# A four-layer graph network on one core: the part ahead of the edge loop laid out anew

## The chip, the core and the metric

The kernel runs on one core of a Trainium2 chip. Four engines share its work: TensorE (PE in the profile; its weight loads are PEld), VectorE (DVE), ScalarE (ACT) and GpSimd (POOL). SyncE (SP) issues most of the DMA transfers. The engines run their own instruction lists in order and wait for each other by semaphores. The metric is the time of one execution in microseconds (us).

## The reference

There are 128 nodes with 512 features and 4096 edges (src, dst). Four residual layers follow each other; `h` is relu(layernorm(x)) each time, and `x` becomes `x + layer(h)`:

```python
# layer 0: a transformer block; attention only along edges (and to oneself)
adj[src, dst] = True; adj[i, i] = True
q, k, v = split(layer_norm(h) @ w_in.T + b_in, 3)            # 8 heads of 64
attn = softmax(q @ k.T / 8 + where(adj, 0, -1e9))
h1 = h + (attn @ v) @ w_out.T + b_out
y  = h1 + relu(layer_norm(h1) @ w1.T + b1) @ w2.T + b2       # 512 -> 2048 -> 512
# layer 1: edge messages
r = edge_attr_8; r = 1.679 * silu(r @ W / sqrt(rows)) three times   # 8 -> 64 -> 64 -> 64
tpw = r @ W_mlp4 / 8                                         # per edge 4 weights of 128
x0, x1 = node features times W_up0, W_up1
messages from x0[src], x1[src], tpw and edge_attr_4; summed per dst; times W_out0, W_out1
# layer 2: (h + sum of neighbours) through 512 -> 1024 -> 512
# layer 3: 512 -> 64 -> 512, then plus the sum of neighbours
```

## The kernel before

Edges lie in 32 chunks of 128, one edge per partition. Gathers and sums per node are matmuls with one-hot matrices. A float32 matmul goes to TensorE as two instructions; where speed matters, a factor is split into a high and a low part of type float32r, which take one instruction each.

**The work ahead of the edge loop** (span 0 to 91 us) is two strands mixed on the same engines. Strand one is layer 0: LayerNorm (L550 to L582), queries and keys (L901), counts of edges per node pair from one-hots `ohs` and `ohd` (L909), scores (L916), softmax on DVE and ACT (L664 to L678, L434), values (L924), transposed probabilities (L932), attention output (L942), projection (L949), second LayerNorm, and the MLP (L983 up, L965 to L967 down, 16 blocks). Strand two is the edge network of layer 1: three small layers (`radial`, L854 and L858), a split of the result into `stk` (L425, L426 on ACT, L640, L643 on DVE), and per chunk two matmuls with the split weights `w4hi`, `w4lo` into one of the PSUM banks 4 to 7 (`paths`, L870, L871), which ACT (or DVE for a few chunks) copies to `tpw` (L406). The constants `T_V ... T_LIFT` say which chunks PE makes between which steps of layer 0. A chunk's bank is used again once it was copied (`taken`).

**One-hots.** DVE and POOL make `ohs` and `ohd` in bfloat16 for the counts (L618, L331). After the attention, DVE and POOL make the dst one-hots a second time, in float32r, as `oh` for the edge loop (L683, L347), since `oh` lies in the memory of the weights `wv` and `wout`. POOL also makes the 32 gather one-hots `gsel` (L354), 28 ahead of the loop and four in it.

**DMA.** SP's list is in order: x, indices, columns, w4, wqk, wv, brow, wout and small weights at once; then after the edge network (its input and hidden values lie in the memory of `w1`) the four parts of `w1`; after the counts (`ohs` and `ohd` lie in the memory of `w2`) the four parts of `w2`; after queries and keys the first half of the src row `src_i`; after the fourth up block the second half.

**Into the loop.** After the MLP, DVE adds the residual (L569), takes statistics, and asks POOL for the root (`root(4)`, L323). POOL reaches that request after 16 `oh` and 28 `gsel`:

```python
pool.wait_ge(proj_mm, 1)
for c in range(OH_DVE, EC):            # 16 oh, L347
    ...
pool.wait_ge(in_srow[0], 16)
for c in range(EC // 2):               # 16 gsel, L354
    select(c)
pool.wait_ge(in_srow[1], 16)
for c in range(EC // 2, SEL_FIRST):    # 12 gsel
    select(c)
root(4)
```

DVE needs the root for `nscale` (L738), then makes `xup_hi` and `xup_lo` (L741, L742), and the loop's first gather waits for these. The loop (`gather`, `scatter`, `messages`) and all behind it are the same before and after, but for what POOL and DVE do beside its first turns.

Of the kernel before, what the change touches and what calls it, by code (L numbers as in the profile page):

```python
# [6 lines left out]
D = 512  # L7
DB = D // 128
E = 4096
EC = E // 128  # L10
SB = 4
# [19 lines left out]
T_V, T_SOFT, T_ATTN, T_PROJ, T_NORM2, T_MLP, T_NORM3, T_LIFT = 4, 8, 9, 11, 19, 21, 26, 28  # L31
POOL_OH = 10
OH_DVE = 16
SEL_FIRST = 28
# [4 lines left out]
LAG = 3  # L39

# [6 lines left out]
def gnn_stack(nc, x_d, cols_d, idx_d, srow_d, feat_d, wm23_d, w4_d, brow_d, b31_d,  # L47
# [5 lines left out]
    with ctx:  # L53
# [21 lines left out]
        o_wv = cursor[0]  # L75
        wv = sb("wv", [128, DB, D], f32)
        wout = sb("wout", [128, DB, D], f32)


        oh = at("oh", o_wv, [128, EC, 128], f32r)  # L80
        o_w1 = cursor[0]
        w1 = sb("w1", [128, 4, DB, 512], f32)
        o_w2 = cursor[0]
# [21 lines left out]
        w2_hi = [at(f"w2_hi{i}", o_tpw + (22 + i) * chunk_bytes, [128, D], f32r) for i in range(4)]  # L105
# [24 lines left out]
        feat_wm1 = at("feat_wm1", o_w1, [2 * RB, SB * HALF + 128], f32)  # L130
        hid = [at(f"hid{i}", o_w1 + 4 * (SB * HALF + 128) + i * 4 * SB * HALF, [128, SB, HALF], f32) for i in range(2)]

        ohs = at("ohs", o_w2, [128, EC, 128], bf16)
        ohd = at("ohd", o_w2 + EC * 256, [128, EC, 128], bf16)
# [61 lines left out]
        def sem(name):  # L196
# [33 lines left out]
        gsel_ready, oh_ready, oh_dve, ysel_ready = sem("gsel_ready"), sem("oh_ready"), sem("oh_dve"), sem("ysel_ready")  # L230
# [15 lines left out]
        by_dve = (1, 2, 26)  # L246


        y0_on_the_way = tuple(c for c in by_dve if c >= T_MLP)
        y0_by_pool = tuple(c for c in range(T_MLP, EC) if c not in by_dve)[:Y0_POOL]  # L250
        y0_early, y0_late = (tuple(c for c in cs if c not in by_dve + y0_by_pool)
                             for cs in (range(T_MLP, T_LIFT + 2), range(T_LIFT + 2, EC)))

        def taken(c):

            n = sum(1 for k in by_dve if k <= c)
            return (tpw_dve, n) if c in by_dve else (tpw_act, c + 1 - n)
# [13 lines left out]
        def _(sp):  # L271
            sp.dma_start(xs[:, :], x_d).then_inc(in_x, 16)
            sp.dma_start(idx_i[:, :, :], idx_d).then_inc(in_idx, 16)
            sp.dma_start(cols[:, :], cols_d).then_inc(in_cols, 16)
            sp.dma_start(w4[:, :], w4_d).then_inc(in_w4, 16)
            sp.dma_start(wqk[:, :, :], wqk_d).then_inc(in_wqk, 16)
            sp.dma_start(wv[:, :, :], wv_d).then_inc(in_wv, 16)
            sp.dma_start(brow[:, :, :], brow_d.partition_broadcast(128)).then_inc(in_brow, 16)
            sp.dma_start(wout[:, :, :], wout_d).then_inc(in_wout, 16)
            sp.dma_start(wup[:, :, :], wup_d).then_inc(in_small, 16)  # L280
# [4 lines left out]
            sp.wait_ge(rad_mm, 12)  # L285
            sp.wait_ge(split_ready, 2 * SB)
            for j in range(4):
                sp.dma_start(w1[:, j, :, :], w1_d[:, j, :, :]).then_inc(in_w1[j], 16)
            sp.wait_ge(counts_mm, 1)
            for j in range(4):  # L290
                sp.dma_start(w2[:, 4 * j:4 * j + 4, :], w2_d[:, 4 * j:4 * j + 4, :]).then_inc(in_w2[j], 16)
            sp.wait_ge(qk_mm, 2)
            sp.dma_start(src_i[0][:, :], srow_d[0:E // 2].partition_broadcast(128)).then_inc(in_srow[0], 16)
            sp.wait_ge(up_mm, 4)
# [14 lines left out]
        def _(pool):  # L309
# [20 lines left out]
            for c in range(EC - POOL_OH, EC):  # L330
                pool.tensor_scalar(ohd[:, c, :], iota_row[:, :], end_f[:, 1, c:c + 1], None,  # L331
                                   ALU.is_equal).then_inc(onehots_pool, 1)

            pool.wait_ge(h_ready, 1)
# [5 lines left out]

            pool.wait_ge(xr_ready, 1)
            pool.wait_ge(hb_ready, 2)
            pool.tensor_tensor(xs[:, :], xs[:, :], xr[:, :], ALU.add).then_inc(hb_ready, 1)

            pool.wait_ge(proj_mm, 1)
            for c in range(OH_DVE, EC):
                pool.tensor_scalar(oh[:, c, :], iota_row[:, :], end_f[:, 1, c:c + 1], None,  # L347
                                   ALU.is_equal).then_inc(oh_ready, 1)
# [8 lines left out]
            pool.wait_ge(in_srow[0], 16)  # L357
            for c in range(EC // 2):
                select(c)
            pool.wait_ge(in_srow[1], 16)  # L360
            for c in range(EC // 2, SEL_FIRST):
                select(c)
            root(4)

            for c in y0_by_pool:
                pool.wait_ge(*taken(c))
                pool.tensor_scalar(tpw[:, c, 128:384], tpw[:, c, 128:384], cols[:, C_Y + 4 * c:C_Y + 4 * c + 1], None,
                                   ALU.mult).then_inc(y0_pool, 1)
            for c in range(EC):
# [5 lines left out]

                if SEL_FIRST + c < EC:
                    select(SEL_FIRST + c)
# [12 lines left out]
        def _(act):  # L390
# [4 lines left out]
            def radial(layer):  # L395
                for s in range(SB):
# [5 lines left out]
            def tpw_out(cs):  # L402
                for c in cs:
                    if c not in by_dve:
                        act.wait_ge(tpw_mm, c + 1)
                        act.activation(tpw[:, c, :], P[4 + c % 4][:, :], ACT.Copy,  # L406
                                       scale=PATH_SCALE).then_inc(tpw_act, 1)

# [7 lines left out]
            radial(0)  # L416
# [119 lines left out]
        def _(dve):  # L536
# [644 lines left out]
```

## Time and profile before

| | us |
|---|---|
| median of 3 runs | 184.85 (181.71 to 184.92) |
| the profiled execution: its time | 184.67 |
| the profiled execution: its span, first to last instruction | 182.9 |
| PE busy | 170.1 (93%) |
| DVE busy | 139.6 (76%) |
| ACT busy | 119.4 (65%) |
| POOL busy | 102.4 (56%) |

The span is what the rows below divide; 1.8 us of the profiled execution lie around it. Matmuls are pipelined and a busy PE also holds time in which it runs at half clock, so its share is an upper bound.

### The profile page before, as it was taken

The numbers are of one execution on the slowest core, as the hardware profiler recorded it, in microseconds if no ns is written. First come the engines' busy times: TensorE is split into PE (matmuls) and PEld (weight loads), VectorE is DVE, ScalarE is ACT, GpSimd is POOL, SyncE is SP. The second block draws the span as 40 slices with busy tenths as digits, with TensorE's granted clock in tenths as the row PEclk, the third lists the DMA queues.
The fourth block names the chain that finished last, engine by engine and source line by source line (L and its number), as shares of the span: only waits on it lengthen the run. The fifth ranks groups of instructions, "written<-read, shape, count | busy, mean of one in ns | idle before, by whom it ended". The sixth has DMA issues, their size and how long they took to land.

```text
span 182.9 us, 2961 instructions
## 1 busy us (share of the span) xinstructions
PE 170.1 (93%) x937; PEld 129.2 (71%) x939; DVE 139.6 (76%) x408; ACT 119.4 (65%) x308; POOL 102.4 (56%) x116
## 2 busy tenths in 40 slices
PE   7999994999999999999479999999999998799994
PEld 2444894857568999998247677777777776589962
DVE  0699998755476998875599999989898936797451
ACT  2266880348269877748489799999999941177200
POOL 2279200000059999999969877767767670380010
PEclk9969998589999999999999999999999999999999
DMA  6999203999960410000000000289200000000001
GB/s 129 434 408 405 67 4 84 426 428 425 421 285 0 161 73 0 2 0 4 0 0 2 0 0 0 47 360 426 90 0 4 0 0 0 0 5 2 0 0 57
DMA packets 4013, 21.72 MB, mean 119 GB/s; under 512 B 717, under 2 KB 1485, under 8 KB 2062
## 3 DMA queue, kind: packets, MB, share of 16 engines
q1 hardware_dynamic: 3822, 21.26, 29.7%
q10 hardware_dynamic: 176, 0.27, 0.5%
q8 instruction: 7, 0.11, 0.2%
q14 instruction: 8, 0.07, 0.1%
HBM read 21.27 MB, written 0.26 MB: 118 GB/s over the span
## 4 chain that ended last, share of the span: by engine, by line
PE 39%; POOL 27%; issue 19%; DVE 10%; DMA 2%; ACT 1%; POOLq 0%; DVEq 0%
POOL gsel L354 11%; PE bank L1022 10%; POOL oh L347 8%; PE bank L1032 4%; PE bank L1029 4%; PE bank L1024 3%; POOL ohd L331 3%; PE bank L1013 3%; PE bank L1014 3%; PE bank L1083 2%; DMA xs<-in_x 2%; POOL rstd L323 2%; PE bank L876 2%; DVE tpw L600 2%; POOL ac_lo L373 1%
## 5 line engine op out<-in xcount | busy, mean ns | idle before, releaser
L373 POOL TENSOR_TENSOR ac_lo<-prod,ac_hi 128x512 fp32r<-128x512 f32 x32 | 41.1, 1285 | 13.6 <-ACT ac_hi L484 13.6
L323 POOL TENSOR_TENSOR rstd<-ve,neghalf 128x1 f32<-128x1 f32 x6 | 3.8, 638 | 55.8 <-DVE ve L548 55.8
L478 ACT ACTIVATE ysel<-oh,cols 128x128 f32<-128x128 f32 x96 | 31.4, 396 | 0.0
L406 ACT ACTIVATE tpw<-bank 128x512 f32<-128x512 f32 x29 | 15.4, 611 | 17.5 <-PE bank L871 17.5
L1022 PE MATMUL bank<-ysel,prod 128*128 128x384 f32 x64 | 25.9, 486 | 0.9 <-DVE prod L762 0.9
L354 POOL TENSOR_SCALAR gsel<-src_i,iota_p 128x128 fp32r<-128x128 int32 x32 | 22.4, 717 | 0.0
L484 ACT ACTIVATE ac_hi<-prod 128x512 fp32r<-128x512 f32 x32 | 19.9, 623 | 1.5 <-DVE prod L759 1.5
L1024 PEld LDWEIGHTS bank<-oh,prod 128*128 128x128 f32 x64 | 12.1, 189 | 8.5
L759 DVE TENSOR_TENSOR prod<-bank,tpw 128x384 f32<-128x384 f32 x32 | 17.5, 546 | 0.0
L870 PE MATMUL bank<-w4hi,stk 128*128 128x512 f32 x32 | 15.1, 471 | 2.1 <-DVE tpw L595 2.1
L983 PE MATMUL bank<-hT,w 128*128 128x128 f32 x128 | 16.6, 275 | 0.2 <-issue 0.2
L983 PEld LDWEIGHTS bank<-hT,w 128*128 128x128 f32 x128 | 15.5, 191 | 0.6 <-ACT hT L412 0.6
L1029 PE MATMUL bank<-ac_hi,oh 128*128 128x512 f32 x32 | 15.2, 474 | 0.0
L1022 PEld LDWEIGHTS bank<-ysel,prod 128*128 128x128 f32 x64 | 12.0, 188 | 4.1 <-ACT ysel L478 1.3
L347 POOL TENSOR_SCALAR oh<-iota_row,end_f 128x128 fp32r<-128x128 f32 x16 | 14.2, 903 | 0.0
L752 DVE SCALAR_TENSOR_TENSOR tdot<-bank,cols,tdot 128x128 f32<-128x128 f32 x32 | 11.1, 348 | 3.6 <-ACT tdot L470 3.3
L871 PE MATMUL bank<-w4lo,stk 128*128 128x512 f32 x32 | 13.5, 422 | 0.0
L1032 PE MATMUL bank<-ac_lo,oh 128*128 128x512 f32 x32 | 12.9, 403 | 0.5 <-POOL ac_lo L373 0.4
L754 DVE TENSOR_TENSOR prod<-bank,tpw 128x256 f32<-128x256 f32 x32 | 13.2, 414 | 0.0
L1013 PE MATMUL bank<-xup_hi,gsel 128*128 128x512 f32 x32 | 12.8, 400 | 0.2 <-DVE xup_lo L742 0.2
L399 ACT ACTIVATE hid<-bank 128x512 f32<-128x512 f32 x12 | 7.2, 597 | 8.8 <-PE bank L854 5.7
L705 DVE TENSOR_TENSOR w_lo<-w,w_hi 128x512 fp32r<-128x512 f32 x16 | 11.3, 703 | 2.1 <-ACT w_hi L461 1.9
(173 smaller groups left out, 427.1 us busy)
## 6 DMA issues: line engine op xcount, KB each, us to landing
w<-in_w SPq DMA_DIRECT2D x8, 1024.0 KB, 11.8
l2w<-in_l2w SPq DMA_DIRECT2D x2, 2048.0 KB, 10.5
wqk<-in_wqk SPq DMA_DIRECT2D x1, 2048.0 KB, 8.8
src_i<-in_srow SPq DMA_DIRECT2D x2, 1024.0 KB, 13.3
wv<-in_wv SPq DMA_DIRECT2D x1, 1024.0 KB, 10.8
wout<-in_wout SPq DMA_DIRECT2D x1, 1024.0 KB, 14.2
brow<-in_brow SPq DMA_DIRECT2D x1, 768.0 KB, 12.2
xs<-in_x SPq DMA_DIRECT2D x1, 256.0 KB, 4.2
```

What stands on the lines that cost most here:

```text
L347: pool.tensor_scalar(oh[:, c, :], iota_row[:, :], end_f[:, 1, c:c + 1], None, ALU.is_equal).then_inc(oh_ready, 1)
L354: pool.tensor_scalar(gsel[g][:, i, :], src_i[g][:, i * 128:(i + 1) * 128], iota_p[:, :], None, ALU.is_equal).then_inc(gsel_ready, 1)
L373: pool.tensor_tensor(ac_lo[b][:, :], prod[b][:, 1:5, :].rearrange("p q u -> p (q u)"), ac_hi[b][:, :], ALU.subtract).then_inc(ac_left, 1)
L478: last = act.activation(ysel[k][:, m, :], one, ACT.Copy, scale=y_of(c, m + 1))
L484: act.activation(ac_hi[k][:, :], prod[k][:, 1:5, :].rearrange("p q u -> p (q u)"), ACT.Copy).then_inc(ac_rounded, 1)
L759: dve.tensor_tensor(p[:, 2:5, :], g[:, 128:512].rearrange("p (m u) -> p m u", m=3), w[:, 2:3, :].broadcast_to([128, 3, 128]), ALU.mult).th ...
L983: last = pe.matmul(P[f % 3][:, 0:128], w1[:, f // 4, j, f % 4 * 128:(f % 4 + 1) * 128], hT[:, j, :], start=j == 0, stop=j == DB - 1, skip_ ...
L1013: pe.matmul(P[k][:, :], sel, xup_hi[:, :], start=True, stop=False)
L1022: pe.matmul(P[7][:, 0:384], p[:, 0, :], ysel[k][:, :, :].rearrange("p m n -> p (m n)"), start=first, stop=last, skip_group_check=True)
L1024: d = pe.matmul(P[7][:, 384:512], p[:, 5, :], oh[:, c, :].bitcast(f32), start=False, stop=last, skip_group_check=True)
L1029: pe.matmul(P[6][:, :], oh[:, c, :], ac_hi[k][:, :], start=first, stop=False, skip_group_check=True)
L1032: pe.matmul(P[6][:, :], oh[:, c, :], ac_lo[k][:, :], start=False, stop=last, skip_group_check=True).then_inc(scattered, 1)
```

## The change

- **Homes.** `oh` gets memory of its own; `wv` and `wout` lie in the last half of `w1`; the edge network's input and hidden values and `ohs` lie in `tpw`. So the first halves of `w1` and `w2` need no wait.
- **DMA order.** `wqk` ahead of `w4`; behind `wout` at once `w2[0]`, `w1[0]`, `w2[1]`, `w1[1]`; after queries and keys `src_i[0]`, `w2[2]`, `w2[3]`; `w1[2]` after the values, `w1[3]` after the projection.
- **One-hots once.** `ohd` is gone. DVE makes 22 and POOL 10 of `oh` early, in float32r; the counts read the upper halves of its numbers as bfloat16 with a step of two. The loop uses the same `oh`.
- **Row groups.** The edge input lies at partitions 0, 32, 64 and 96, so the first edge layer's four matmuls use four groups of 16 rows; scores and attention outputs alternate between two halves of the array.
- **Pairs.** Two chunks are made together: two full matmuls with `w4hi`, then two on half of the rows with `w4lo`. The chunk order is `ORDER`; three pairs fall into the softmax, six between it and the MLP, two into the MLP, five after it.
- **Engines.** ACT makes `qkT` (8 instructions in place of 2 on DVE); POOL makes the low parts of two of four `stk`; POOL's two additions of `brow` wait for the transposed probabilities, the third for `zn`; DVE splits the first two `w2` chunks ahead of the projection; POOL makes all 32 `gsel` ahead of `root(4)`; DVE takes chunks at positions 23, 27, 30 instead of 1, 2, 26, and three fewer multiplications by y0 stand ahead of the loop.

```diff
-T_V, T_SOFT, T_ATTN, T_PROJ, T_NORM2, T_MLP, T_NORM3, T_LIFT = 4, 8, 9, 11, 19, 21, 26, 28
+T_SOFT, T_PROBT, T_ATTN, T_PROJ, T_NORM2, T_MLP, T_DOWN, T_NORM3, T_LIFT = 2, 4, 6, 8, 16, 18, 22, 26, 30
+DOWN_AT = (6, 10)
+ORDER = [8 * s + 4 * h + j for s in range(4) for j in range(4) for h in range(2)]
+BANK = [4 + p % 4 if p < T_MLP else 5 + (p - T_MLP) % 3 if p < T_DOWN else (5, 6, 7, 4)[(p - T_DOWN) % 4]
+        for p in range(EC)]
...
 # SP
+            for j in range(2):
+                sp.dma_start(w2[:, 4 * j:4 * j + 4, :], ...)
+                sp.dma_start(w1[:, j, :, :], ...)
...
-            sp.wait_ge(rad_mm, 12)
-            sp.wait_ge(split_ready, 2 * SB)
-            for j in range(4):
-                sp.dma_start(w1[:, j, :, :], ...)
-            sp.wait_ge(counts_mm, 1)
-            for j in range(4):
-                sp.dma_start(w2[:, 4 * j:4 * j + 4, :], ...)
             sp.wait_ge(qk_mm, 2)
             sp.dma_start(src_i[0][:, :], ...)
+            for j in range(2, 4):
+                sp.dma_start(w2[:, 4 * j:4 * j + 4, :], ...)
+            sp.wait_ge(v_mm, 1)
+            sp.dma_start(w1[:, 2, :, :], ...)
+            sp.wait_ge(proj_mm, 1)
+            sp.dma_start(w1[:, 3, :, :], ...)
             sp.wait_ge(up_mm, 4)
             sp.dma_start(src_i[1][:, :], ...)
...
 # POOL
+            for s in (2, 3):
...
+                pool.tensor_tensor(stk[s][64:128, 0, :], h[0:64, :], stk[s][0:64, 0, :], ALU.subtract)
...
+                pool.tensor_tensor(stk[s][0:64, 1, :], h[64:128, :], stk[s][64:128, 1, :], ALU.subtract)
+            pool.wait_ge(probT_mm, 2)
             pool.wait_ge(h_ready, 1)
             pool.tensor_tensor(un[:, :], hn[:, :], brow[:, 0, :], ALU.add)
...
             root(3)
+            pool.wait_ge(h_ready, 3)
             pool.tensor_tensor(xs[:, :], xs[:, :], xr[:, :], ALU.add)
-            pool.wait_ge(proj_mm, 1)
-            for c in range(OH_DVE, EC):
-                pool.tensor_scalar(oh[:, c, :], ...)
...
-            for c in range(EC // 2, SEL_FIRST):
-                select(c)
+            for g in range(2):
+                pool.wait_ge(in_srow[g], 16)
+                for c in range(g * EC // 2, (g + 1) * EC // 2):
+                    select(c)
             root(4)
...
 # PE
+            def paths(ps):
+                for p in ps[::2]:
...
+                    for i in (p, p + 1):
+                        if BANK[i] in BANK[:i]:
+                            pe.wait_ge(*taken(max(k for k in range(i) if BANK[k] == BANK[i])))
...
+                    pe.matmul(P[BANK[p]][:, :], low, w4hi[:, :], start=True, stop=False)
+                    pe.matmul(P[BANK[p + 1]][:, :], high, w4hi[:, :], start=True, stop=False)
+                    pe.matmul(P[BANK[p]][:, :], low[0:64, :], w4lo[0:64, :], start=False, stop=True)
+                    pe.matmul(P[BANK[p + 1]][:, :], high[64:128, :], w4lo[64:128, :], start=False, stop=True)
...
-                last = pe.matmul(P[1][:, 0:128], ohs[:, c, :], ohd[:, c, :], ...)
+                last = pe.matmul(P[1][:, 0:128], ohs[:, c, :], oh[:, c, :].bitcast(bf16)[:, 1::2], ...)
...
-            for g in range(2):
-                for b in range(4):
+            for b in range(4):
+                for g in range(2):
                     last = pe.matmul(P[2 + g][:, b * 128:(b + 1) * 128], qkT[rows, b, :], qkT[rows, 4 + b, :], ...)
```

## Rows read from the trace of the kernel before

**Rows 1.** Page, part 4: the chain that ended last, by line

```profile
POOL gsel L354 11%; PE bank L1022 10%; POOL oh L347 8%; PE bank L1032 4%; PE bank L1029 4%; PE bank L1024 3%; POOL ohd L331 3%; PE bank L1013 3%; PE bank L1014 3%; PE bank L1083 2%; DMA xs<-in_x 2%; POOL rstd L323 2%; PE bank L876 2%; DVE tpw L600 2%; POOL ac_lo L373 1%
```

**Rows 2.** The same chain in order of time: start us, us, what

```profile
54.24 14.13 POOL oh L347 x16
68.38 19.87 POOL gsel L354 x28
88.25 0.55 POOL rstd L323
```

**Rows 3.** Busy time by stretch: stretch, length, five engines' busy us (starts), clock, DMA

```profile
28.50:30.80 2.30, 0.00 (x0) 0.00 (x0) 2.24 (x5) 0.00 (x0) 0.00 (x0) 1.00 0.24 39
...
56.30:82.10 25.80, 25.77 (x224) 25.80 (x225) 21.37 (x54) 19.83 (x50) 25.80 (x32) 1.00 0.12 42
82.10:91.30 9.20, 6.92 (x36) 5.10 (x35) 4.97 (x14) 5.92 (x14) 9.20 (x15) 1.00 0.01 2
91.30:151.10 59.80, 58.41 (x256) 43.15 (x256) 53.14 (x165) 54.98 (x159) 45.49 (x39) 1.00 0.18 71
```

**Rows 4.** The same view, the two stretches at half clock

```profile
10.45:13.87 3.42, 3.42 (x8) 1.87 (x9) 3.35 (x17) 1.99 (x4) 3.42 (x6) 0.50 1.01 419
...
30.93:37.76 6.83, 6.83 (x25) 5.76 (x26) 5.25 (x15) 2.70 (x12) 0.00 (x0) 0.50 0.97 402
```

**Rows 5.** Timeline of PE: start us, us, engine, line, operation, tiles, shapes, count

```profile
6.40 4.00 PE L854 MATMUL bank<-feat_wm 16*128 16x512 f32 x8
...
19.38 7.31 PE L901 MATMUL bank<-hT,wqk 128*128 128x128 f32 x64
26.52 1.95 PE L909 MATMUL bank<-ohd,ohs 128*128 128x128 bf16 x32
...
46.88 3.60 PE L949 MATMUL bank<-wout,oT 128*128 128x512 f32 x8
```

**Rows 6.** Busy time of the score matmuls (L916) alone, by stretch: PE, PEld, clock, DMA

```profile
30.80:31.76 0.96, 0.93 (x4) 0.93 (x5) 0.57 0.61 196
31.76:32.45 0.69, 0.69 (x8) 0.69 (x8) 0.50 1.04 439
```

**Rows 7.** Timeline of ACT: a run of chunk copies

```profile
50.96 3.05 ACT L406 ACTIVATE tpw<-bank 128x512 f32<-128x512 f32 x6 [3.26 <-PE bank L871]
```

**Rows 8.** Timeline of DVE, rows of one-hots, softmax and second LayerNorm

```profile
9.29 0.55 DVE L581 TENSOR_SCALAR zn<-hn,mv,rstd 128x512 f32<-128x512 f32 x1 [0.67 <-POOL rstd L323]
...
14.50 5.63 DVE L618 TENSOR_SCALAR ohs<-iota_rb,end_f 128x128 bf16<-128x128 bf16 x20
...
32.86 0.69 DVE L664 SCALAR_TENSOR_TENSOR prob<-bank,mask 128x512 f32<-128x512 f32 x1 [1.11 <-PE bank L916]
...
39.09 0.87 DVE L678 TENSOR_SCALAR prob<-prob,srec 128x128 f32<-128x128 f32 x4
...
46.56 1.65 DVE L683 TENSOR_SCALAR oh<-iota_row,end_f 128x128 fp32r<-128x128 f32 x8
...
50.51 0.69 DVE L699 TENSOR_TENSOR xr<-bank,un 128x512 f32<-128x512 f32 x1 [2.30 <-PE bank L949]
...
53.02 1.50 DVE L581 TENSOR_SCALAR zn<-xr,mv,rstd 128x512 f32<-128x512 f32 x1 [0.69 <-POOL rstd L323]
```

**Rows 9.** Page, part 5: line, engine, operation, shapes, count | busy us, mean ns | idle before

```profile
L373 POOL TENSOR_TENSOR ac_lo<-prod,ac_hi 128x512 fp32r<-128x512 f32 x32 | 41.1, 1285 | 13.6 <-ACT ac_hi L484 13.6
```

**Rows 10.** Timeline of PE, 45.6 to 46.6 us

```profile
45.42 0.49 PE L942 MATMUL bank<-probT,vn 128*64 128x128 f32 x3
45.84 0.50 PE L870 MATMUL bank<-w4hi,stk 128*128 128x512 f32 x1
46.18 0.39 PE L871 MATMUL bank<-w4lo,stk 128*128 128x512 f32 x1
46.41 0.40 PE L870 MATMUL bank<-w4hi,stk 128*128 128x512 f32 x1
```

**Rows 11.** The tile src_i: its two transfers, issue to landing

```profile
DMA to landing us min/median/max: 4.7/13.3/21.8
```

More of the change, by code:

```diff
@@ L128, in gnn_stack @@
         gsel = [at(f"gsel{g}", o_src[g], [128, EC // 2, 128], f32r) for g in range(2)]
[L130 to L134, printed above, removed]
+        feat_wm1 = at("feat_wm1", o_tpw, [FEAT_ROWS, HALF + 128], f32)
+        hid = [at(f"hid{i}", o_tpw + (12 + 4 * i) * chunk_bytes, [128, SB, HALF], f32) for i in range(2)]
+        ohs = at("ohs", o_tpw + 5 * chunk_bytes, [128, EC, 128], bf16)
         o = o_w1 + 4 * 128 * (EC // 2)
@@ L393, in _, with radial @@
             act.preload_act_table(ACT.Silu)
-            def radial(layer):
-                for s in range(SB):
+            def radial(layer, blocks):
+                for s in blocks:
                     act.wait_ge(rad_mm, SB * layer + s + 1)
@@ L622, in _ @@
+            dve.wait_ge(h_ready, 1)
+            link(dve.bn_stats(stats[:, 0, :], hn[:, :]))
+            stat(1)
+            dve.wait_ge(idx_cast, 1)
+            onehot(ohs, iota_rb, 0, range(3))
+            dve.wait_ge(rstd_ready, 2)
+            dve.tensor_scalar(zn[:, :], hn[:, :], mv[:, 0:1], rstd[:, :], ALU.subtract, ALU.mult).then_inc(h_ready, 1)
+            onehot(ohs, iota_rb, 0, range(3, 7))
             dve.wait_ge(in_cols, 16)
@@ L632, in _, with low_half @@
             dve.tensor_tensor(w4lo[:, :], w4[:, :], w4hi[:, :], ALU.subtract).then_inc(w4_split, 1)
-            onehot(0, ohs, range(12, EC))
-            onehot(1, ohd, range(EC - POOL_OH))
-            for s in range(SB):
+            def low_half(s):
                 h = hid[0][:, s, :]
@@ L727, in _ @@
                     split_w2(j + 2)
[L728 to L729 removed]
+                for p in range(j * T_DOWN // F0B, (j + 1) * T_DOWN // F0B):
+                    times_y0(p)
             dve.wait_ge(hb_ready, 3)
@@ L849, in transposes, with radial @@
                 last.then_inc(signal, 1)
-            def radial(layer):
-                for s in range(SB):
+            def radial(layer, blocks):
+                for s in blocks:
                     if layer == 0:
-                        pe.matmul(P[4 + s][:, :], feat_wm1[:, SB * HALF:], feat_wm1[:, s * HALF:(s + 1) * HALF],
+                        rows = slice(32 * s, 32 * s + 2 * RB)
+                        pe.matmul(P[4 + s][:, :], feat_wm1[rows, HALF:], feat_wm1[rows, 0:HALF],
                                   start=True, stop=True).then_inc(rad_mm, 1)
@@ L908, in _ @@
             for c in range(EC):
-                last = pe.matmul(P[1][:, 0:128], ohs[:, c, :], ohd[:, c, :], start=c == 0, stop=c == EC - 1)
+                last = pe.matmul(P[1][:, 0:128], ohs[:, c, :], oh[:, c, :].bitcast(bf16)[:, 1::2],
+                                 start=c == 0, stop=c == EC - 1)
             last.then_inc(counts_mm, 1)
             pe.wait_ge(qk_ready, 2)
-            for g in range(2):
-                rows = slice(64 * g, 64 * g + 64)
-                for b in range(4):
+            for b in range(4):
+                for g in range(2):
+                    rows = slice(64 * g, 64 * g + 64)
                     last = pe.matmul(P[2 + g][:, b * 128:(b + 1) * 128], qkT[rows, b, :], qkT[rows, 4 + b, :],
                                      start=True, stop=True)
-                last.then_inc(scores_mm, 1)
-            pe.wait_ge(w4_split, 1)
-            pe.wait_ge(split_ready, 2 * SB)
-            paths(range(0, T_V))
+                    if b == 3:
+                        last.then_inc(scores_mm, 1)
             pe.wait_ge(in_wv, 16)
```

327 lines of the change are left out of this document (165 added, 162 removed).

## The prediction

> **What bounds the kernel now.** I read the chain that ended last first. By line its largest item is not a matmul: POOL's `gsel` has 11% of the span and POOL's `oh` 8% [rows 1]. In order of time they stand back to back: 16 `oh` from 54.24, 28 `gsel` from 68.38, then the root of the third LayerNorm at 88.25 [rows 2]. The reader is to see that POOL runs through without a pause, and that the root, a small operation, stands behind 34 us of one-hots. Next I read busy time by stretch [rows 3]. In the MLP (56.3 to 82.1) PE is busy 25.77 of 25.80 us, so there PE is the bound and POOL only runs beside it. Behind the MLP PE is busy 6.92 of 9.20 us: there POOL ends last. In the loop (91.3 to 151.1) PE is busy 58.41 of 59.80 us, and the change leaves its instructions as they are. From 28.5 to 30.8 PE does nothing: it waits for DVE's `qkT`. So POOL's 34 us on the chain are worth little by themselves. The loop can start earlier only if the MLP does, and ahead of the MLP PE is the bound with two faults: that idle stretch, and two stretches at half clock (granted 0.50, that is 1.2 of 2.4 GHz), 3.42 and 6.83 us long [rows 4].
>
> **The change, part by part.** I follow PE to the MLP, from the MLP to the loop, and through the loop.
>
> *First edge layer.* Four matmuls on 16 rows stand in line: 4.00 us for 8 instructions [rows 5]. On four row groups they can overlap. That the array does this is shown by the scores, whose first four use one half of the rows and whose last four the other: before the two meet, 4 instructions start in 0.96 us, then 8 in 0.69 us, all near half clock [rows 6]. Bounds: 1.0 us if all four run at once, 4.0 if none do. I take 2.0, since the two instructions of one matmul still follow each other. The rest up to queries and keys keeps its work. Before, queries and keys start at 19.38 [rows 5], with 3.42 us at half clock on the way [rows 4], which cost 1.7. PE had been busy ahead of that fall, but only with 16-row matmuls; now two full ones come earlier. I take full clock here, so the start moves by 2.0 + 1.7 less 0.3 for ScalarE's pace, to 16.0; the other end is 17.7.
>
> *Queries, keys, counts, scores.* 64 instructions in 7.1 us (19.38 to the counts' start), then counts 1.95 us [rows 5]: 16.0 + 7.1 + 2.0 = 25.1. The wait of 2.3 us [rows 3] goes, because ACT makes the second half of `qkT` while PE counts: four instructions of at most 0.5 each (a copy four times as wide takes that [rows 7]) against 1.95. Late next are the one-hots, built once: DVE still has 25 `ohs` and 22 `oh` to make after about 11.7, at 0.21 each (8 in 1.65) [rows 8] 21.6, at 0.28 (20 in 5.63, beside POOL) [rows 8] 24.9. The counts need them at 23.1, so this costs nothing or 1.8; I take nothing, since POOL's additions that ran beside the slow row are moved away. The strided bfloat16 read has no row: as now (0) or twice as long (+2.0); I take 0. Scores on alternating halves take half their slots, 1.1 us with the change of tiles: 26.2.
>
> *Softmax.* From the first score read (32.86) to the last probability (39.09 + 0.87) it takes 7.1 us [rows 8]. A chunk copy stood in front of the exponentials on ACT; it goes, about 0.6: 26.2 + 6.4 = 32.6. The values (3.4 us at full clock) and three pairs lie beside it. Transposes and the third pair, 1.5: 34.1. Attention output on alternating column halves 1.0, its bias 0.9 with the waits: 36.0. Projection 3.5 (3.60 with the pipeline's end [rows 5]): 39.5. Beside it lie DVE's two splits of `w2`, four instructions of at most 0.69 (the addition `xr` [rows 8]); without that cover they would cost 2.8. POOL's four low parts, nearest row 1.285 [rows 9], are 5.1 us from about 22; behind them stand two additions of the same kind until about 36, before `xr` asks. So `xr` runs at 39.8 against 50.51 [rows 8].
>
> *To the MLP.* From `xr` to the first up block it takes 56.3 - 50.5 = 5.8 us [rows 3, 8]. `zn` took 1.50 beside POOL's addition, and 0.55 without it at 9.29 [rows 8]; the new wait keeps POOL off: -0.95. Queued behind POOL's wait are only that addition and `gsel`. On the other side four pairs stand ahead of the transposes, and a pair waits until both of its banks are copied: ACT needs 0.51 a copy (6 in 3.05) [rows 7], so 4.1 us for eight, +0.5. 39.8 + 5.8 - 0.95 + 0.5 = 45.2, which is 11.1 earlier.
>
> *A pair.* A chunk's matmul follows the one before after 0.23 us (46.18 to 46.41) [rows 10]; two chunks cost 0.92 now. With the two half-array ones at the same time a pair is three slots, 0.69. But a change of tiles costs: the last of the half-column matmuls starts at 45.64 (three from 45.42, 0.11 apart), the next full one only at 45.84, and that one's successor after 0.34 instead of 0.23 [rows 10]. That is 0.09 + 0.11 = 0.20 for a change; a pair has two: 1.09. I take 1.0. The Trainium skill, TensorEngine Tiling (Array Packing), section Tiling Modes, says that changing the mode, not only the tile, drains the array, which speaks against these pairs; the rows agree with 0.20 a change. By that rule a pair is 1.09 and the total 0.4 us higher than mine, without it 0.69 and about 1.4 lower.
>
> *MLP to loop.* 25.8 [rows 3] plus two pairs: 27.8, to 73.0; their four copies fit on ACT, busy 19.83 of 25.80 us [rows 3]. The weights are there: some 15 MB ahead of the MLP at the 419 GB/s of the early stretch [rows 4] are 36 us, and only `w1[3]` is issued later (39.5), for block 12. POOL starts its 32 `gsel` at about 44; at 0.71 each (28 in 19.87) [rows 2] they take 23 us, done at 67 if the second half of `src_i` is there by 56. So the root is made when asked, at about 75. Late next is PE: in place of 9.2 us [rows 3] I count 2.2 for the residual and statistics, 0.7 to the transposes' end, two pairs of 1.0 that wait for DVE's and ACT's copies of the banks, the lift 1.2, `xup_hi` and `xup_lo` 1.5: 7.6. First gather 80.6 against 91.3: 10.7 earlier.
>
> *Loop and behind.* POOL has no `gsel` in the first turns; bounds 0 and 1.5; I take 0.7. The tail is the same.
>
> Sum: 184.67 - 10.7 - 0.7 = 173.3, against the profiled execution's own 184.67, which is 0.2 under the median of 184.85. A measurement here tells about 2% from no change.
>
> **Rivals.** (a) *Half clock and serial tiles.* With ACT's and DVE's softmax to wait for, PE has gaps, and before both halves of the clock came after thin stretches [rows 3, 4]. If it is at half at the start (+1.7) and once again for 6.83 us around values and projection (+3.4, partly hidden), it gives 177.5 to 178.5. For it: the gap of 2.30 us before the second fall. Against: 82.1 to 91.3 has idle time too and keeps 1.00 [rows 3]. If the row groups do not overlap at all (the change does not do what it says there), 1.4 and 2 pairs' worth go the same way: 176.
>
> (b) *More is won.* Pairs at 0.69, loop +0.8, first layer at 1.0: 173.3 - 1.4 - 0.8 - 1.0 = 170.1.
>
> (c) *The gain stays small.* One-hots (+1.8), strided counts (+2.0), both falls of the clock (+5.1) and pairs at 1.09 (+0.4) together: 182.6. Each has its own row; all at once is unlikely.
>
> (d) *Slower: POOL's chain comes back.* All 32 `gsel` now stand ahead of the root, 4 more than before. The first transfer of `src_i` took 21.8 us, the second 4.7 [rows 11]. The root is late once the second half lands after 75 - 16 x 0.71 = 63.6; each us later costs one. SP issues it at about 49.5 behind only 1 MB. To be slower than 184.67 it must land after 75, 25 us after its issue. Against: before, it met an empty queue in the same place and took 4.7 [rows 11]. At 21.8 it would land at 71.3 and give 181; slower by 2% asks for 79.
>
> **How the numbers follow.** Forecast (171 to 176.5) 0.66, (a) 0.16, (b) 0.09, (c) 0.06, (d) 0.03. Predicted 173.3. The range goes from 169 to 179.5: down to (b) with another us, up to (a) with either unknown of the counts on top. Faster by over 2% (under 181.1) hold the forecast, (a) and (b): 0.91; same: (c), 0.06; slower: (d), 0.03.
>
> **What would show it.** Queries and keys start at 16 to 17.7; no idle stretch ahead of the scores; first up block near 45; MLP near 27.8 long; root within 1 us of its request; first gather near 80.6; loop 59 to 60. I am wrong if the up blocks start after 50, if PE waits for the one-hots or for ACT's `qkT` by over 2 us, or if the root still ends last ahead of the loop.

## The result, and the profile after

The changed kernel takes 176.05 us (median of 4 runs, 175.99 to 176.33) against 184.33 of the kernel before (181.71 to 184.92, its three earlier runs and one more): ratio 0.962, 95% interval 0.957 to 0.967. The profiled execution took 176.04 us, with a span of 174.2. The forecast of 173.3 had the sign, the mechanism and the range, and was 2.7 us too low.

From the page of the profile after, the granted clock in tenths over 40 slices (9 is 90% or more) and the chain that ended last, by engine:

```profile
PEclk9999999999999999999999999999999999999999
...
PE 81%; DVE 11%; ACT 4%; issue 2%; POOL 1%; DVEq 0%
```

Both stretches at half clock [rows 4] are gone, and GpSimd, whose `gsel` and `oh` had 19% of the chain [rows 1], has 1%. That is no accident of one execution: the mean granted clock is 0.998 to 1.00 in all 12 executions of the changed kernel (these and those of the experiments), and 0.962 to 0.972 in the 27 of the kernel before that stand beside the experiments. TensorE's timeline ahead of the projection, which answers to [rows 5]:

```profile
6.41 1.14 PE L861 MATMUL bank<-feat_wm 16*128 16x512 f32 x8
...
15.91 7.31 PE L919 MATMUL bank<-hT,wqk 128*128 128x128 f32 x64
23.06 2.01 PE L927 MATMUL bank<-oh,ohs 128*128 128x128 bf16 x32
25.00 1.16 PE L935 MATMUL bank<-qkT 64*128 64x128 f32 x16
26.09 3.70 PE L941 MATMUL bank<-wv,hT 128*128 128x512 f32 x8
...
37.55 3.70 PE L966 MATMUL bank<-wout,oT 128*128 128x512 f32 x8 [1.19 <-DVE oT L698]
```

Up to the values each start is within about 0.1 us of the forecast: queries and keys 15.91 (16.0), counts 23.06 (23.1), scores 25.00 (25.1), their end, where the values start, 26.09 (26.2). The idle stretch of 2.30 us ahead of the scores is gone. The 1.19 us at the end of the last row are new: TensorE waits for VectorE's `oT`. The same place on VectorE, then on GpSimd:

```profile
33.28 1.80 DVE L662 TENSOR_TENSOR stk<-hid,stk 64x512 fp32r<-64x512 f32 x1
35.12 1.66 DVE L665 TENSOR_TENSOR stk<-hid,stk 64x512 fp32r<-64x512 f32 x1
36.81 0.69 DVE L698 TENSOR_TENSOR oT<-bank,cols 128x512 f32<-128x512 f32 x1
...
33.25 1.29 POOL L358 TENSOR_TENSOR un<-hn,brow 128x512 f32<-128x512 f32 x1 [4.98 <-PE bank L951]
34.49 1.74 POOL L360 TENSOR_TENSOR xs<-xs,brow 128x512 f32<-128x512 f32 x1
```

The two instructions of `low_half(1)` (L662, L665) take 1.80 and 1.66 us; the two of `low_half(0)`, of the same shape, take 0.69 each at 21.5 us (same timeline). Beside the long ones run GpSimd's two additions, and the second of these is itself 1.74 us long, where the first is 1.29.

GpSimd's selections, once 28 behind 16 `oh` [rows 2], and the root:

```profile
45.69 23.85 POOL L372 TENSOR_SCALAR gsel<-src_i,iota_p 128x128 fp32r<-128x128 int32 x32
77.11 0.73 POOL L330 TENSOR_TENSOR rstd<-ve,neghalf 128x1 f32<-128x1 f32 x1 [7.58 <-DVE ve L581]
```

All 32 are done at 69.5, then GpSimd is idle for 7.58 us until VectorE asks for the root. Busy time by stretch (length; PE, PEld, DVE, ACT, POOL busy with starts; clock; DMA), to be read against [rows 3]: the MLP, MLP to loop, the loop.

```profile
47.10:75.20 28.10, 28.09 (x234) 26.77 (x233) 20.58 (x53) 22.09 (x55) 22.43 (x30) 1.00 0.11 40
75.20:83.20 8.00, 7.08 (x34) 3.77 (x33) 5.70 (x16) 4.99 (x11) 5.26 (x6) 1.00 0.00 1
83.20:142.40 59.20, 57.86 (x256) 43.15 (x256) 52.05 (x164) 54.44 (x158) 40.99 (x32) 1.00 0.18 72
```

| start of | before | forecast | after |
|---|---|---|---|
| queries and keys | 19.38 | 16.0 | 15.91 |
| counts | 26.52 | 23.1 | 23.06 |
| addition `xr` | 50.51 | 39.8 | 41.29 |
| MLP | 56.33 | 45.2 | 47.16 |
| first gather | 91.32 | 80.6 | 83.23 |
| message sums behind the loop | 151.38 | | 142.76 |

The loop takes 59.53 us against 60.06; what lies behind it is the same.

### The profile page after: what moved, and what is told of

It reads as the page before. It is cut to its first block, busy times and chain, and to the rows that moved or that the text cites. A ratio compares the mean times of both kernels' runs of the same rounds, so it can differ in the third digit from the quotient of the medians.

```text
span 174.2 us, 2954 instructions
## 1 busy us (share of the span) xinstructions
PE 163.6 (94%) x937; PEld 120.0 (69%) x939; DVE 131.0 (75%) x386; ACT 121.2 (70%) x316; POOL 95.8 (55%) x104
## 4 chain that ended last, share of the span: by engine, by line
PE 81%; DVE 11%; ACT 4%; issue 2%; POOL 1%; DVEq 0%
PE bank L1042 11%; PE bank L1000 9%; PE bank L1052 4%; PE bank L919 4%; PE bank L1049 4%; PE bank L865 4%; PE bank L1033 4%; PE bank L1044 4%; PE bank L1034 4%; PE bank L982 4%; PE bank L983 3%; PE bank L984 3%; PE bank L903 3%; PE bank L1101 3%; PE bank L966 2%
## 5 line engine op out<-in xcount | busy, mean ns | idle before, releaser
L372 POOL TENSOR_SCALAR gsel<-src_i,iota_p 128x128 fp32r<-128x128 int32 x32 | 23.8, 765 | 0.0
L1034 PE MATMUL bank<-xup_lo,gsel 128*128 128x512 f32 x32 | 12.7, 396 | 0.0
L503 ACT ACTIVATE tdot<-bank,cols 128x128 f32<-128x128 f32 x32 | 11.6, 363 | 1.4 <-PE bank L1034 0.8
L1044 PE MATMUL bank<-oh,prod 128*128 128x128 f32 x64 | 12.3, 274 | 0.0
L765 DVE SCALAR_TENSOR_TENSOR bank<-bank,cols,tdot 128x128 f32<-128x128 f32 x32 | 11.1, 348 | 0.0
```

What stands on the lines that cost most here:

```text
L372: pool.tensor_scalar(gsel[g][:, i, :], src_i[g][:, i * 128:(i + 1) * 128], iota_p[:, :], None, ALU.is_equal).then_inc(gsel_ready, 1)
L1034: pe.matmul(P[k][:, :], sel, xup_lo[:, :], start=False, stop=True).then_inc(gathered, 1)
L1044: d = pe.matmul(P[7][:, 384:512], p[:, 5, :], oh[:, c, :].bitcast(f32), start=False, stop=last, skip_group_check=True)
```

## The experiments

Two questions were open: where the time came from, and where 2.7 us stayed. Twelve runs stand in three groups of four, each group on one chip beside the kernel before (182.9 to 183.1 median). Some executions of the variants have a mean clock of 0.98 to 0.99 and take up to 3.8 us longer than the fastest of the same kernel; in the profiles such a clock is one stretch of 3.41 us at half clock, named where it bears on a reading. Starts of two profiles differ also for a reason ahead of the change: the first radial matmul waits for twelve warming matmuls, which end at 5.50 to 6.47 us in the kernels whose first layer is that of the changed kernel, and their queries and keys start at 15.16 to 15.93. Small differences of starts are therefore taken from a common event, or between profiles that start alike.

**The changed kernel itself, twice.** No edit.

> The changed kernel itself, to have its time beside the others on the same chip: 176.0 us within 0.5. Both theories expect the same.

> The changed kernel as it is, beside the other three on the same chip: 176.0 within 0.5, its ratio to the kernel before 0.957 to 0.967, as on the first chip. If the chip of this call lets TensorE fall to half clock somewhere, as two profiles of the last call showed for 3.41 us, up to 1.5 us more.

176.01 us (ratio 0.963, 0.956 to 0.970) and 175.71 (0.959, 0.953 to 0.966), in the first and the third group. The two chips agree to 0.3 us.

**Pairs on full rows.**

```diff
-  pe.matmul(P[BANK[p]], low[0:64, :], w4lo[0:64, :], ...)
-  pe.matmul(P[BANK[p + 1]], high[64:128, :], w4lo[64:128, :], ...)
+  pe.matmul(P[BANK[p]], low, w4lo, ...)
+  pe.matmul(P[BANK[p + 1]], high, w4lo, ...)
```

> Only edit: the two half-array matmuls of a pair become full ones (all 128 rows, as before the change), so a pair is four full slots and no change of tiles. Theory: a pair costs 1.09 us because of two changes of tiles, four full slots cost 0.92; some 9 of 16 pairs stand on PE's path (four and one ahead of the MLP, two in it, two ahead of the first gather), so 9 x 0.17 = 1.5 us faster, 174.5 (174.0 to 175.2). Rival: the half-array pair saves a slot of 0.23 where it stands, so 9 x 0.23 = 2.1 us slower, 178.1. Second rival: PE does not end last there, no change (within 0.4).

175.02 us, ratio 0.958 (0.952 to 0.963): 1.0 less than the changed kernel in the same group. A pair in the MLP of the changed kernel, and one ahead of the MLP in this one:

```profile
57.20 0.40 PE L884 MATMUL bank<-w4hi,stk 128*128 128x512 f32 x1
57.43 0.40 PE L885 MATMUL bank<-w4hi,stk 128*128 128x512 f32 x1
57.76 0.50 PE L886 MATMUL bank<-w4lo,stk 64*128 64x512 f32 x1
57.76 0.49 PE L887 MATMUL bank<-w4lo,stk 64*128 64x512 f32 x1
58.19 1.05 PE L1000 MATMUL bank<-hT,w 128*128 128x128 f32 x7
```

```profile
45.69 0.47 PE L884 MATMUL bank<-w4hi,stk 128*128 128x512 f32 x1
45.99 0.39 PE L885 MATMUL bank<-w4hi,stk 128*128 128x512 f32 x1
46.22 0.40 PE L886 MATMUL bank<-w4lo,stk 128*128 128x512 f32 x1
46.45 0.40 PE L887 MATMUL bank<-w4lo,stk 128*128 128x512 f32 x1
```

The two half-row matmuls do start at one time (57.76), but 0.33 us behind the full one instead of 0.23, and the next full one comes 0.43 after them. On full rows every step from the second on is 0.23. The MLP, with two pairs in it, falls from 28.05 us (the changed kernel in this group) to 27.72, which is 0.165 a pair; from the MLP's end to the first gather 0.33 more is won. The expected 1.5 would be all nine pairs; those ahead of the MLP gave only 0.35 together. One reason stands in the trace: TensorE still waits there for the copy of a bank (0.20 us in the changed kernel, 0.36 here, `<-ACT tpw`). The half-array pairs are a loss here, in all 1.0 us.

**`low_half(1)` earlier**, right behind `low_half(0)` and ahead of the softmax; then together with the edit above.

```diff
             low_half(0)
+            low_half(1)
...
-            low_half(1)
             dve.wait_ge(o_mm, 1)
```

> Only edit: DVE makes the low part of the second stk right after the first, in the 2.2 us in which it waits for the counts, instead of behind the transposed probabilities, where POOL's two additions run beside it (1.80 and 1.66 us instead of 0.69 each). Theory: these two stand in front of the attention output's bias on DVE, PE waits 1.19 us for that bias, and everything behind shifts: 1.2 to 1.4 us faster, 174.7. Rival: POOL's additions then collide with the next thing on DVE (bias, w2 splits) and the projection or xr is as late as before: no change (within 0.4).

> Both edits. Theory: different stretches of the same path, so the gains add: 2.5 to 3.0 us faster than the changed kernel, 173.3, which is what was forecast for the change without the two losses. Rival: with one loss gone the other is hidden; the gain is that of the larger one alone, 174.5.

175.30 us (0.959, 0.952 to 0.966) and 174.61 (0.955, 0.948 to 0.962): 0.7 and 1.4 less than the changed kernel, where 1.2 to 1.4 and 2.5 to 3.0 were expected. The second time is near its rival's 174.5, but one loss does not hide the other: alone the edits give 1.0 and 0.7, together 1.4. The timeline of the second, VectorE and GpSimd:

```profile
22.89 1.65 DVE L662 TENSOR_TENSOR stk<-hid,stk 64x512 fp32r<-64x512 f32 x1
24.57 1.65 DVE L665 TENSOR_TENSOR stk<-hid,stk 64x512 fp32r<-64x512 f32 x1
26.25 0.29 DVE L672 TENSOR_TENSOR adj<-bank,ident 128x128 f32<-128x128 f32 x1
...
22.44 1.55 POOL L347 TENSOR_TENSOR stk<-hid,stk 64x512 fp32r<-64x512 f32 x1 [6.53 <-ACT stk L433]
24.14 1.53 POOL L351 TENSOR_TENSOR stk<-hid,stk 64x512 fp32r<-64x512 f32 x1
```

The halves are as long here, beside GpSimd's splits, so `adj` starts at 26.25 instead of 25.1, the softmax is late, and TensorE is idle for 0.86 us ahead of the transposes. The expectation was wrong that only the additions stretch them: GpSimd's subtractions do it too.

**GpSimd's additions earlier**, ahead of its splits; then together with the pairs on full rows.

```diff
+            pool.tensor_tensor(un, hn, brow[:, 0, :], ALU.add)
+            pool.tensor_tensor(xs, xs, brow[:, 1, :], ALU.add)
             pool.wait_ge(onehots_pool, POOL_OH)
...
             for s in (2, 3): ...
-            pool.wait_ge(probT_mm, 2)
-            pool.tensor_tensor(un, hn, brow[:, 0, :], ALU.add)
-            pool.tensor_tensor(xs, xs, brow[:, 1, :], ALU.add)
```

> GpSimd's two additions un and xs stand ahead of its two splits instead of behind the probabilities' transposes; everything else is the changed kernel's. Theory (the softmax step lost its time because the two halves of low_half(1) ran beside these two additions and took 1.80 and 1.66 us, not 0.69): the two halves take about 0.7 us again, TensorE's idle 1.19 us ahead of the output product L942 goes, the MLP's first matmul comes 1.1 to 1.4 us earlier (47.1 to about 45.8), and the kernel takes 174.6 to 175.0 against 176.0. Price that the theory allows: VectorE's one-hots between 16 and 22 us run beside the additions and may take longer each, which costs the end only if the counts become late. Rival (it is VectorE's own instruction that is long here, whatever GpSimd does): the halves keep 1.7 us each, and the time stays at 176.0.

> Both edits together: GpSimd's additions moved ahead of its splits, and the second-part products of the paired weight chunks on full 128 rows again (four full slots and no change of tiling). Theory (the two losses lie one behind the other on TensorE's path, and each edit gives back its own): 1.0 us from the pairs, as that edit gave alone, plus 1.0 to 1.4 from the additions, so 173.6 to 174.0, faster than both kernels. Rival (the engine that then ends last ahead of the MLP is ScalarE or VectorE, which already paced the pairs ahead of the transposes): only 0.3 to 0.6 us more than the pairs' 1.0, so 174.4 to 174.7.

178.05 us (176.49 to 179.33) and 176.52 (176.01 to 177.06), against 176.01 and 175.71 of the changed kernel in the other two groups (it did not run in this one): no gain, where 174.6 to 175.0 and 173.6 to 174.0 were expected. VectorE in the profile of the first, the 176.49, at full clock:

```profile
22.11 1.64 DVE L656 TENSOR_TENSOR w4lo<-w,w4hi 128x512 fp32r<-128x512 f32 x1
23.79 1.65 DVE L662 TENSOR_TENSOR stk<-hid,stk 64x512 fp32r<-64x512 f32 x1
25.47 1.64 DVE L665 TENSOR_TENSOR stk<-hid,stk 64x512 fp32r<-64x512 f32 x1
27.14 0.29 DVE L671 TENSOR_TENSOR adj<-bank,ident 128x128 f32<-128x128 f32 x1
...
34.95 0.69 DVE L662 TENSOR_TENSOR stk<-hid,stk 64x512 fp32r<-64x512 f32 x1
```

`low_half(1)` takes 0.69 again (34.95), so the additions were what had stretched it. But VectorE's 22 one-hots, beside the additions now, take 6.47 us instead of 4.39; hence `w4lo` and `low_half(0)`, which in the changed kernel are done about when GpSimd's splits begin, slide into these and take 1.64 to 1.65 each. `adj` starts 4.8 us behind the counts' start instead of 2.1, and that eats the gain: TensorE is idle for 2.56 us ahead of the transposes. In the second kernel the same idle time is 2.50 us, and there the stretch that holds its end is at half clock:

```profile
33.14 1.09 PE L950 MATMUL bank<-ident,prob 128*128 128x128 f32 x4 [2.50 <-DVE prob L692]
```

```profile
32.70:36.11 3.41, 2.97 (x10) 2.49 (x11) 3.04 (x11) 2.59 (x9) 0.00 (x0) 0.50 1.01 423
```

**GpSimd's additions later**, behind `low_half(1)`, with the pairs on full rows.

```diff
             pool.wait_ge(probT_mm, 2)
+            pool.wait_ge(split_ready, 4)
...
             pool.tensor_tensor(un, hn, brow[:, 0, :], ALU.add)
```

> GpSimd's two additions un and xs wait for VectorE's low_half(1) (they are wanted only at xr, five microseconds later), and the second-part products of the paired chunks are on full 128 rows. Theory (VectorE and GpSimd take turns when both read two buffers of SBUF; moving either ahead of the softmax only moves the collision to the splits there, moving the additions behind low_half(1) finds an idle VectorE): the two halves take 0.69 us each, oT comes 2.1 us earlier and TensorE then waits for its second pair alone, so L942's output product starts 1.0 to 1.2 us earlier than in the changed kernel, the MLP's first matmul 1.3 to 1.6 earlier (with the pairs' share), and the kernel takes 173.4 to 174.0, 2.0 to 2.6 less than the changed kernel and faster than both. Rival (the collision finds the next place again: oT, the MLP's weight splits or xr become late beside the moved additions): no more than the pairs' 1.0, so 174.8 to 175.2.

173.49 us (173.37 to 173.76), ratio 0.947 (0.941 to 0.954): 2.2 less than the changed kernel in the same group (175.47 to 175.91), so ahead of both kernels. VectorE, GpSimd and TensorE:

```profile
33.03 0.69 DVE L663 TENSOR_TENSOR stk<-hid,stk 64x512 fp32r<-64x512 f32 x1
33.74 0.69 DVE L666 TENSOR_TENSOR stk<-hid,stk 64x512 fp32r<-64x512 f32 x1
35.09 0.69 DVE L699 TENSOR_TENSOR oT<-bank,cols 128x512 f32<-128x512 f32 x1 [0.66 <-PE bank L959]
...
36.02 1.43 DVE L710 CAST w_hi<-w 128x512 fp32r<-128x512 f32 x1
...
34.65 1.28 POOL L359 TENSOR_TENSOR un<-hn,brow 128x512 f32<-128x512 f32 x1 [6.63 <-issue]
...
36.01 3.60 PE L966 MATMUL bank<-wout,oT 128*128 128x512 f32 x8
```

Now VectorE waits 0.66 us for the attention output, and TensorE starts the projection without a gap. Counted from the start of queries and keys, the projection comes 1.3 us earlier than in the changed kernel and the MLP 1.6, as expected or a little more; `oT` comes 1.5 earlier and not 2.1, for it then waits for TensorE. The rival is there in small: the additions now meet a cast of `w2`, which takes 1.43 us instead of 0.43 (L710; L709 in the changed kernel, at 37.63). It costs nothing, since `xr` behind it still waits 0.41 us for TensorE. The starts are those of the forecast: `xr` 39.65 (39.8), MLP 45.27 (45.2), first gather 80.74 (80.6), though not term by term, since a pair here is four full slots. The later additions were not run alone: their share, 1.2 us, is 2.2 less the 1.0 of the pairs.

**The four row groups in line.** The edge input at partitions 0 to 15 again, four matmuls in one row group.

```diff
-  rows = slice(32 * s, 32 * s + 2 * RB)
-  pe.matmul(P[4 + s], feat_wm1[rows, HALF:], feat_wm1[rows, 0:HALF], ...)
+  pe.matmul(P[4 + s], feat_wm1[:, SB * HALF:], feat_wm1[:, s * HALF:(s + 1) * HALF], ...)
```

> The first radial product takes its four parts from one row group again, one behind the other, as before the change; everything else is the changed kernel's. Theory (the four row groups run at one time, 1.14 us instead of 4.00, and what stands behind them on TensorE comes earlier by that): the first radial product takes 4.0 us again, what follows starts up to 2.9 us later, of which 1.2 to 2.9 us reach the end if the queries' start is set by TensorE, and the clock stretch at half speed near 10 to 14 us comes back or not: 177.2 to 178.9 without it, up to 179.4 with it. Rival (the loads of the weights and the layernorm set the start of the queries, not the radial product): no change, 176.0 within 0.3, and the start of the queries stays at 15.9.

179.59 us median (176.61 to 180.41), above and below what was expected. The profiled run, at full clock throughout, is the 176.61:

```profile
5.37 3.69 PE L860 MATMUL bank<-feat_wm 16*128 16x512 f32 x8
...
16.40 0.83 PE L918 MATMUL bank<-hT,wqk 128*128 128x128 f32 x6
```

From the first radial matmul to queries and keys it is 11.03 us, against 9.50 in the changed kernel: 1.5 of the 2.55 us that the row groups save arrive there; behind the serial matmuls ScalarE sets the pace (`hid`, one each 0.86 us). The same 1.5 is still there at the MLP. But this profile's warming matmuls end early, and the changed kernel in the third group, whose first radial matmul starts as early (5.48), takes 9.97 us, since TensorE then waits 0.49 us for VectorE's `zn`; against it 1.1 us are left, and 1.0 of time (176.61 against 175.62). So the row groups are worth 1.0 to 1.5 us; the rival's "no change" is out, but the layernorm that it named does hold part of the saving back. The other three runs have a mean clock of 0.98 to 0.99 and took 179.5 to 180.4; their traces were not taken, so that the serial matmuls bring the half clock back is not shown.

**GpSimd loaded.** Sixteen one-hots into a spare buffer ahead of the selections.

```diff
+            pool.wait_ge(proj_mm, 1)
+            for c in range(16):
...
+                pool.tensor_scalar(spare, iota_row, end_f[:, 1, 16 + c:17 + c], None, ALU.is_equal)
```

> GpSimd makes 16 more one-hots of 128x128, one behind the other, into a spare buffer that nobody reads, between its addition of the projection and the 32 selections for the gather; everything else is the changed kernel's. Theory (GpSimd's chain of selections no longer bounds the gather in the changed kernel: it ends at 69.5 and the root behind it is asked for at 77.1, so it has 7.6 us of room): 16 of them at 0.6 to 0.75 us add 9.6 to 12 us, so the root comes 2.0 to 4.4 us late and the gather and the end move by that: 178 to 180.5. Rival (GpSimd has more room, since the root is not the last to be waited for): no change, 176.0 within 0.4. A second rival (there is no room at all): the whole 9.6 to 12 us are seen, 185.6 or more.

177.29 us (176.68 to 177.71), less than the 178 to 180.5 expected. GpSimd, then VectorE:

```profile
80.82 0.57 POOL L332 TENSOR_TENSOR rstd<-ve,neghalf 128x1 f32<-128x1 f32 x1
...
81.42 0.15 DVE L754 TENSOR_SCALAR nscale<-rstd 128x1 f32<-128x1 f32 x1 [3.26 <-POOL rstd L332]
```

The root is 4.3 us late (asked for at 76.5), yet from the MLP's residual to the first gather it is only 9.27 us against 8.05 (the changed kernel in the first group), 1.2 more: in the changed kernel two pairs and the lift stand on TensorE between root and `xup_hi`, and cover 3 us. GpSimd has more room than its idle time shows. A stretch at half clock follows this late gather (83.87 to 87.28).

**Two parts of the old loss, in the kernel before.** Twelve selections moved into the loop; and TensorE kept busy in its idle stretch (`keep_clock(8)` is eight matmuls of 512 columns into a bank that nobody reads).

```diff
-SEL_FIRST = 28
+SEL_FIRST = 16
```

```diff
             last.then_inc(counts_mm, 1)
+            pe.wait_ge(rad_act, 3 * SB)
+            keep_clock(8)
             pe.wait_ge(qk_ready, 2)
```

> The kernel before with SEL_FIRST 16 instead of 28: GpSimd makes 16 selections ahead of the root and the other 16 inside the loop, one more per chunk there. Theory (GpSimd's selections are 27% of the chain of waits of the kernel before, but other work stands right behind them, so they were worth little by themselves): the root and the gather come at most 3.7 us earlier and the loop loses 0 to 2 us, since each turn of GpSimd gets a selection of 0.61 us beside its 1.28 us: 1 to 3 us less in all. Rival (the share of the chain is what the selections cost): 12 selections of about 0.7 us, 8 us less. Second rival (the loop is bound by GpSimd at once): 1 us more or worse.

> The kernel before with eight 512-column bf16 products into an unused bank, made between the counts and the scores, where TensorE stood idle for 2.35 us. Theory (the stretch at half clock that follows, 6.83 us, is a consequence of that idle time, and costs what its matmuls take over their full-clock time): the stretch goes, the scores take 1.1 to 1.5 us instead of 3.02, and the transposes of the probabilities come 1 to 3.4 us earlier; of that the end sees 1 to 3.4 us: 180 to 182.5 against 183. Rival (GpSimd's selections bound the gather in the kernel before, and they don't depend on TensorE): the MLP starts earlier, the root does not, and the time stays within 0.5 us.

The first took 181.96 us median (178.84 to 182.17) against 182.88 (181.70 to 184.34): 0.9 less, within the spread of either, where 1 to 3 were expected. GpSimd in its trace:

```profile
67.99 12.55 POOL L354 TENSOR_SCALAR gsel<-src_i,iota_p 128x128 fp32r<-128x128 int32 x16
84.03 0.57 POOL L323 TENSOR_TENSOR rstd<-ve,neghalf 128x1 f32<-128x1 f32 x1 [3.48 <-DVE ve L548]
```

The root no longer waits for GpSimd (which is idle for 3.48 us). Against the profile of [rows 2] the first gather comes 3.1 us earlier (88.23; 0.4 of it from an earlier MLP), the loop takes 0.4 longer, and the span is 2.7 shorter. That profile is of one of the longer executions, though (184.67), so 0.9 in the medians and 2.7 in the traces are the two ends of what the twelve selections were worth. It is not 8: `gsel` had 11% of the chain [rows 1] (the 27% of the expectation is all of GpSimd's work), and it stood above an MLP that TensorE fills.

The second took 182.10 us, ratio 0.995 (0.991 to 0.998), in the expected range and yet only 0.8 less than the kernel before. Its stretches by clock, the place of the old second fall in the middle:

```profile
9.40:16.23 6.83, 6.83 (x12) 2.93 (x11) 6.69 (x32) 2.90 (x6) 6.27 (x10) 0.50 0.97 405
30.93:37.76 6.83, 6.83 (x34) 4.45 (x32) 5.46 (x16) 3.79 (x17) 0.00 (x0) 1.00 0.99 419
87.91:91.32 3.41, 3.41 (x9) 2.18 (x8) 2.90 (x8) 2.63 (x7) 2.75 (x4) 0.50 0.00 0
```

That fall is gone, and counts to values take 7.19 us, 10.83 before: 3.6 won there. But in this profile the first fall is twice as long (queries and keys start at 20.55, 1.2 later) and a third comes at the first gather, so the span is only 2.3 shorter than that of the profile before. That the edit made the first fall longer is not shown: in 10 of the 27 executions of the kernel before the mean clock is 0.962, which by my estimate is some 14 us at half clock, over 3 more than its profile has [rows 4]. The rival is wrong too: the root came 2.7 us earlier, for GpSimd's chain itself begins behind `xr`.

## Why the prediction was right, and by how much it was off

**What bounds.** Right. The loop starts earlier because the MLP does: the MLP starts 9.2 us earlier, the gather 8.1. GpSimd's shorter chain lets that arrive; by itself, twelve selections fewer, it gave 0.9 (medians) to 2.7 (traces). Which share each other part has in the 9.2 us (ScalarE's `qkT`, the alternating halves, the order of pairs and transfers) is read from the starts of one profile; those parts were not undone one by one.

**First edge layer.** 16.0 against 15.91, in part by luck. Of the 3.5 us, 1.0 to 1.5 are the row groups (1.7 was taken: 2.0 less 0.3). They overlap fully, 1.14 us, so the lower bound was the truth and they saved 2.55 to 2.86 us on TensorE; ScalarE's pace and the layernorm took back more than the 0.3. The two errors cancel. The rest, 2.0 to 2.5, is more than the 1.7 that the forecast gave the half clock; what else is in it was not taken apart.

**Queries to scores, softmax.** Right to 0.1: nothing waits for the one-hots (VectorE's end at 20.4, the counts start at 23.06), the strided bfloat16 read costs nothing (32 matmuls in 2.01 us against 1.95 [rows 5]), scores 1.16 against 1.1, last probability 32.66 against 32.6.

**The step that failed** is "Attention output on alternating column halves 1.0, its bias 0.9 with the waits: 36.0". `oT` ended at 37.50. The waits were undersized: `low_half(1)` stands ahead of the bias on VectorE and took 3.5 us in place of 1.4, since the change puts GpSimd's additions beside it. The forecast saw those additions ("before `xr` asks") only as work that must be done in time, not as work that lengthens what runs beside it, though it had used that effect itself for `zn` (1.50 beside an addition, 0.55 without [rows 8]). It cost 1.5 us, and with the additions moved behind it `low_half(1)` takes 1.4 again. The wait that the change gives `zn`'s neighbour did what was expected, in VectorE's timeline after:

```profile
43.80 0.55 DVE L718 TENSOR_SCALAR zn<-xr,mv,rstd 128x512 f32<-128x512 f32 x1 [0.68 <-POOL rstd L330]
```

**A pair.** 1.0 was taken, 1.09 was measured (four full slots 0.92, plus 0.165). The drain at a change of mode, which the prediction cites from the Trainium skill, TensorEngine Tiling (Array Packing), section Tiling Modes, was the right one to believe: the trace agrees with steps of 0.33 and 0.43 us where full rows have 0.23, and 0.69 was out of reach. Together with banks that wait for copies, this is `xr` to MLP 5.87 against 5.35, MLP 28.03 against 27.8, MLP to gather 8.04 against 7.6: 1.2 us in all.

**Loop.** 0.5 gained, 0.7 taken. So 1.5 + 1.2 + 0.2 is 2.9; a tail shorter by 0.1 and roundings take it to 2.7. The kernel with later additions and full rows gives back 2.2 of it and lands at 173.5.

**Rivals.** (a) was wrong for this kernel, whose clock stays at full speed; variants show that it is near. Of (b) only the overlap of the row groups came, and only 1.0 to 1.5 us of that reached queries and keys. Of (c) only the pair at 1.09 came. (d) did not come: the second half of `src_i` was issued at 51.86 and GpSimd never waited for it, and the loaded kernel shows that a root 4.3 us late costs 1.2.

## What to carry to other kernels

Before an instruction is moved to a second engine, ask what the first will run beside it: an engine's idle time is no room if its work then stretches the neighbour that is on the path. Of two places that both fit, take the one where the neighbour waits for a third engine; here one added wait was worth 1.2 us (by difference), and two reorderings gave 0.7 and nothing. A single pair of half-array matmuls between full ones lost 0.165 us to the changes of tiling; whether longer runs gain was not tried on these shapes. And a large share of the chain on an off-path engine is worth what the engine behind it could not fill, 0.9 to 2.7 us of 34 here.

## What the hardware showed that I had not expected

**VectorE and GpSimd take turns.** VectorE's subtraction of two SBUF operands, 0.69 us alone, took 1.64 to 1.80 where it started behind one of GpSimd's additions or subtractions, and 0.69 in each place from which these were moved away; GpSimd's own went from 1.27 to 1.5 or 1.74. Which of the two is stretched goes by who starts first. In the changed kernel VectorE's half starts 0.20 us ahead and keeps its time, and GpSimd's subtraction is the long one:

```profile
22.23 0.69 DVE L665 TENSOR_TENSOR stk<-hid,stk 64x512 fp32r<-64x512 f32 x1
...
22.43 1.63 POOL L347 TENSOR_TENSOR stk<-hid,stk 64x512 fp32r<-64x512 f32 x1 [6.13 <-ACT stk L433]
```

With the pairs on full rows the same two start the other way round, GpSimd at 22.35 and VectorE at 22.55, and take 1.29 and 1.65. The Trainium skill, SBUF — State Buffer, section Who interferes with whom, states the clash: a VectorE instruction with two SBUF inputs contends with a GpSimd instruction that reads SBUF. The traces above agree with it. By that rule the additions' place would have been seen as the fault beforehand. The traces also show it for VectorE instructions with a single tensor as input: `zn` 1.50 instead of 0.55 [rows 8], the cast of `w2` 1.43 instead of 0.43.

**Sixteen-row matmuls on four row groups** ran all at one time: 8 instructions in 1.14 us, 3.69 to 4.00 in line.

**The half clock moves.** Filling the idle time ahead of one fall took that fall away (and 3.6 us with it), yet others stand longer or new in the same profile. In the kernels above, a fall covered the end of 2.50 us of idle TensorE (33.14) in one and followed 1.49 us of it in another (83.87), while the changed kernel with 1.19 us kept full clock, and so did the kernel with the earlier additions behind 2.56 us (at 32.49; 1.00 from there to 36.0). What decides it is not settled by these runs.
